# First-stage row sums and pooled context on VectorE, scatters and transposes moved

## The diff under test

Row sums (`hc @ w1`) leave TensorE: VectorE multiplies x1 by a broadcast row of w1 and sums in the same instruction. The pooled context leaves it too: TensorE spreads the softmax weights over all partitions with two small products, and VectorE multiplies them into the transposed x1 and sums, four times a step. The weights' lower halves go from GpSimd to VectorE, and ScalarE makes the upper half in one instruction instead of two. GpSimd's four scatters of a step are parted around the first normalisation, for a pair one step later. The transposes of x2 go near the end of TensorE's step, and the router works on pair i-4, so that the pipeline has one step more.

```diff
-        s_ps = bank(5)[:, 2 * P:2 * P + 2]
-        pc_ps, hc_ps = bank(5)[:, 2 * P + 8:2 * P + 10], bank(5)[:, 2 * P + 16:2 * P + 20]
+        p_ps = bank(5)[:, 0:2 * P].rearrange("p (s n) -> p s n", s=2)
...
+        prod = a.take(W2)
+        w1row = a.take(D)
+        vsel = qT[0:2, 0:2 * P].rearrange("p (s n) -> p s n", s=2)
...
-        STEPS = range(-1, NP + 3)
+        STEPS = range(-1, NP + 4)
...
-            def unit_lo(u):
-                pool.wait_ge(whi_s, u + 1)
-                g.tensor_tensor(wall[:, u, 1, :], stage[u % 4], wall[:, u, 0, :], ALU.subtract).then_inc(wlo_s, 1)
-
-            for i in range(-1, NP + 5):
-                a, c, e = i, i - 2, i - 5
+            def scatter(e, s):
+                for k in range(TOPK):
+                    n = s * TOPK + k
+                    pool.indirect_dma_start(
+                        out=xs[:, :], out_offset=bass.IndirectOffsetOnAxis(ap=posr[:, e // 2 % 2, e % 2 * 4 + n:e % 2 * 4 + n + 1], axis=0),
+                        in_=xrow[e % 4][:, s, :], in_offset=None).then_inc(row_out[e % 4], 16)
+
+            for i in range(-1, NP + 6):
+                a, c, e = i, i - 2, i - 6
                 if real(e):
                     pool.wait_ge(posr_s, e // 2 + 1)
                     pool.wait_ge(xlo_s, e + 1)
-                    for s in range(2):
-                        for k in range(TOPK):
-                            n = s * TOPK + k
-                            pool.indirect_dma_start(
-                                out=xs[:, :], out_offset=bass.IndirectOffsetOnAxis(ap=posr[:, e // 2 % 2, e % 2 * 4 + n:e % 2 * 4 + n + 1], axis=0),
-                                in_=xrow[e % 4][:, s, :], in_offset=None).then_inc(row_out[e % 4], 16)
-                if i >= 0 and 2 * i < UNITS:
-                    unit_lo(2 * i)
+                    scatter(e, 0)
                 if real(a):
                     pool.wait_ge(gated_s, a + 1)
                     pool.wait_ge(x_in[a % 3], 16 * turn(a, 3) + 16)
                     wait(pool, x1_s, a)
                     g.tensor_tensor(x1pre, th, x_sb[a % 3], ALU.add).then_inc(addx_s, 1)
                     norm_pool(pool, mv1, mv1_s, nrm1, ve1_s, rs1_s, mr1_s, nb1_s, x1_s, a)
-                if i >= 0 and 2 * i + 1 < UNITS:
-                    unit_lo(2 * i + 1)
+                if real(e):
+                    scatter(e, 1)
...
-                s_.activation(stage[u % 4], stage[u % 4], ACT.Copy, scale=WSCALE).then_inc(wsc_s, 1)
-                act.wait_ge(wsc_s, u + 1)
-                s_.copy(wall[:, u, 0, :], stage[u % 4]).then_inc(whi_s, 1)
+                s_.activation(wall[:, u, 0, :], stage[u % 4], ACT.Copy, scale=WSCALE).then_inc(whi_s, 1)
...
-                    s_.activation(vdiag[:, :], ident[0:2, 0:2], ACT.Copy, scale=vinv[:, 0:1]).then_inc(vdiag_s, 1)
+                    s_.activation(vsel, ident[0:2, 0:2].unsqueeze(2).to_broadcast([2, 2, P]), ACT.Copy, scale=vinv[:, 0:1]).then_inc(vsel_s, 1)
...
-                    wait(act, hc_mm, a - 1)
+                    wait(act, dot_s, 2 * (a - 1))
+                    wait(act, x1T_mm, a - 1)
...
             for i in STEPS:
-                a, b, c, d = i, i - 1, i - 2, i - 3
+                a, b, c, d = i, i - 1, i - 2, i - 4
+                if real(b):
+                    dve.wait_ge(x1_s, b + 1)
+                    for s in range(2):
+                        v.scalar_tensor_tensor(out=two(prod)[:, s, :], in0=two(x1[b % 2])[:, s, :], scalar=1.0, in1=w1row,
+                                               op0=ALU.mult, op1=ALU.mult, accum_out=scol[:, s:s + 1]).then_inc(dot_s, 1)
...
+                for u in range(max(2 * i, 0), min(2 * i + 2, UNITS)):
+                    dve.wait_ge(whi_s, u + 1)
+                    v.scalar_tensor_tensor(out=wall[:, u, 1, :], in0=stage[u % 4], scalar=WSCALE, in1=wall[:, u, 0, :],
+                                           op0=ALU.mult, op1=ALU.subtract).then_inc(wlo_s, 1)
...
-                    v.tensor_copy(pcol[:, :], pc_ps).then_inc(pcol_s, 1)
...
-                    dve.wait_ge(hc_mm, b + 1)
-                    v.tensor_copy(hc[:, :], hc_ps).then_inc(hc_s, 1)
+                    dve.wait_ge(pc_mm, b + 1)
+                    for s in range(2):
+                        for ch in range(DC):
+                            k = ch * 2 + s
+                            last = v.scalar_tensor_tensor(out=prod[:, k * P:(k + 1) * P], in0=x1T[b % 2][:, k * P:(k + 1) * P], scalar=1.0,
+                                                          in1=p_ps[:, s, :], op0=ALU.mult, op1=ALU.mult, accum_out=hc[:, k:k + 1])
+                    last.then_inc(hc_s, 1)
...
-                if real(d):
-                    pe.wait_ge(xlo_s, d + 1)
-                    wait(pe, x2T_s, d)
-                    row = xrow[d % 4][:, :, 0:D].bitcast(F16)
-                    for s in range(2):
-                        for k in range(2 * DC):
-                            last = tr(x2T_ps[:, (k * 2 + s) * P:(k * 2 + s + 1) * P], row[:, s, k * P:(k + 1) * P], ident_h[:, :])
-                    last.then_inc(x2T_mm, 1)
...
-                            mm(sim_ps[:, s, :], part(qT, ch, s), part(cT_sb[b % 2], ch, s), start=ch == 0, stop=ch == DC - 1)
-                    for s in range(2):
-                        for ch in range(DC):
-                            last = mm(s_ps[:, s:s + 1], part(x1T[b % 2], ch, s), wsim_sb[:, 0, ch:ch + 1],
-                                      start=ch == 0, stop=ch == DC - 1)
+                            last = mm(sim_ps[:, s, :], part(qT, ch, s), part(cT_sb[b % 2], ch, s), start=ch == 0, stop=ch == DC - 1)
...
-                if real(d):
-                    pe.wait_ge(x2T_s, d + 1)
+                if real(e):
+                    pe.wait_ge(x2T_s, e + 1)
                     pe.wait_ge(rw_s, 2)
+                    wait(pe, lg_s, e)
                     wait(pe, bpw_s, min(a + 1, NP))
-                    wait(pe, count_s, d // 2)
+                    wait(pe, count_s, e // 2)
...
-                    pe.wait_ge(vdiag_s, b + 1)
-                    mm(pc_ps, erow[:, :], vdiag[:, :], start=True, stop=True).then_inc(pc_mm, 1)
-                if real(d) and d % 2:
-                    h = d // 2
+                    pe.wait_ge(vsel_s, b + 1)
+                    for s in range(2):
+                        last = mm(p_ps[:, s, :], vsel[:, s, :], erow[:, :], start=True, stop=True)
+                    last.then_inc(pc_mm, 1)
...
+                if real(d):
+                    pe.wait_ge(xlo_s, d + 1)
+                    wait(pe, x2T_s, d)
+                    row = xrow[d % 4][:, :, 0:D].bitcast(F16)
+                    for s in range(2):
+                        for k in range(2 * DC):
+                            last = tr(x2T_ps[:, (k * 2 + s) * P:(k * 2 + s + 1) * P], row[:, s, k * P:(k + 1) * P], ident_h[:, :])
+                    last.then_inc(x2T_mm, 1)
...
-                if real(b):
-                    pe.wait_ge(pcol_s, b + 1)
-                    for s in range(2):
-                        for ch in range(DC):
-                            last = mm(hc_ps[:, ch * 2 + s:ch * 2 + s + 1], two(x1[b % 2])[:, s, ch * P:(ch + 1) * P],
-                                      pcol[:, s:s + 1], start=True, stop=True)
-                    last.then_inc(hc_mm, 1)
```

More of the change, by code:

```diff
@@ L70, in two, with build @@
     return ap.rearrange("p (s n) -> p s n", s=2)
-def build(nc, x, ctxt, xT, cT, Bw, CwT, gwT, gate_b, log_decay, w_sim, b_sim, W_qv, b_qv, rwT, ebias, wunits,
+def build(nc, x, ctxt, xT, cT, Bw, CwT, gwT, gate_b, log_decay, w_sim, w_sim1, b_sim, W_qv, b_qv, rwT, ebias, wunits,
           c_ident, c_tri, c_iota8, c_iotap, c_jrow, c_ereg, c_third, out, xs, ys, x2d, x2Td):
@@ L150, in build @@
         nvmax = sb("nvmax", [2, 1])
+        scol = sb("scol", [P, 2])
         vsum = sb("vsum", [2, 1])
@@ L153, in build @@
         erow = sb("erow", [2, P])
-        vdiag = sb("vdiag", [2, 2])
-        pcol = sb("pcol", [P, 2])
         hc = sb("hc", [P, 4])
@@ L258, in build @@
             "pool_k pow_s exp_s rw_s bias_s dk_s set_mm apow_s gm_s wplus_s pad_s")
-        wsc_s, whi_s, wlo_s = sems("wsc_s whi_s wlo_s")
-        bp_mm, gate_mm, x2T_mm, sim_mm, cum_mm, lg_mm, aT_mm, rank_mm, qv_mm, hq_mm, pc_mm, x1T_mm, hc_mm = sems(
-            "bp_mm gate_mm x2T_mm sim_mm cum_mm lg_mm aT_mm rank_mm qv_mm hq_mm pc_mm x1T_mm hc_mm")
+        whi_s, wlo_s = sems("whi_s wlo_s")
+        bp_mm, gate_mm, x2T_mm, sim_mm, cum_mm, lg_mm, aT_mm, rank_mm, qv_mm, hq_mm, pc_mm, x1T_mm = sems(
+            "bp_mm gate_mm x2T_mm sim_mm cum_mm lg_mm aT_mm rank_mm qv_mm hq_mm pc_mm x1T_mm")
         th_s, x2T_s, aexp_s, aT_s, verow_s, x1_s, hqT_s, x1T_s, x2_s, xhi_s, qT_s = sems(
             "th_s x2T_s aexp_s aT_s verow_s x1_s hqT_s x1T_s x2_s xhi_s qT_s")
+        dot_s = sem("dot_s")
         bpw_s, nsmax_s, vcol_s, gated_s, rinv_s, anorm_s, bn1_s, mv1_s, lg_s, m8_s, i8_s, idx_s, oh_s, ohb_s, xmeta_s = sems(
```

(41 more changed lines are left out.)

## What the kernel has to compute

```python
# block 1: gated decay scan
Bu_proj = (x @ B_w.T) @ C_w.T
x = layernorm(x + sigmoid(x @ gate_w.T + gate_b) * exclusive_scan(decay, Bu_proj))
# block 2: attention to the context hq, hc = x
Sim = (hc @ w1)[:, :, None] + (hq @ w2)[:, None, :] + einsum('bid,bjd->bij', hc * w3, hq) + b_sim
hq_hat = softmax(Sim, 2) @ hq
Batt = softmax(max(Sim, 2), 1)
hc_bar = einsum('bi,bid->bd', Batt, hc)          # the pooled context
x = layernorm(x + concat([hc, hq_hat, hc * hq_hat, hc * hc_bar]) @ W_qv + b_qv)
# block 3: top 2 of 8 experts (256 -> 512 -> 256, silu gated) and one shared expert
x = layernorm(x + moe(x) + shared(x))
```

## Baseline

| what | before |
|---|---|
| time, median of 3 runs | 1456.49 us |
| profiled execution | 1455.16 us |
| its span | 1453.2 us |
| TensorE matmul / weight load busy | 94% / 81% |
| VectorE, ScalarE, GpSimd busy | 52%, 45%, 42% |

### Profiler output for the unedited kernel

The page is one execution under the profiler, slowest core; times in us unless marked ns, Lnnn a source line. Parts: engine busy times, 40 slices in busy tenths (PEclk is TensorE's granted clock), DMA queues, the critical chain, the costliest instruction groups (busy, mean ns, idle before and its releaser), DMA issues.

```text
span 1453.2 us, 33376 instructions
## 1 busy us (share of the span) xinstructions
PE 1368.7 (94%) x10942; PEld 1172.5 (81%) x10943; DVE 758.8 (52%) x1869; ACT 647.5 (45%) x1157; POOL 609.8 (42%) x880
## 2 busy tenths in 40 slices
PE   2799999999999997789999999999999997999996
PEld 1588888888888886578888888888888886888885
DVE  3345454554555543445454545545454545776767
ACT  0466666666666553233333333333333333444443
POOL 0346676767767554402222222222222233444344
PEclk9799999999999997799999999999999998999998
DMA  7345554554544421323222222222222224555553
GB/s 205 96 134 155 154 169 158 160 163 153 173 158 135 130 87 67 124 67 72 71 65 66 65 69 63 67 63 67 65 67 67 65 78 160 171 163 176 167 161 123
DMA packets 200800, 167.89 MB, mean 116 GB/s; under 512 B 113852, under 2 KB 160578, under 8 KB 200706
## 3 DMA queue, kind: packets, MB, share of 16 engines
q1 hardware_dynamic: 179042, 122.74, 31.2%
q0 software_dynamic: 12960, 35.54, 6.4%
q10 hardware_dynamic: 8704, 8.39, 1.6%
HBM read 83.06 MB, written 64.91 MB: 102 GB/s over the span
## 4 chain that ended last, share of the span: by engine, by line
PE 58%; POOL 23%; issue 14%; DVE 2%; DMA 2%; SPq 1%; ACT 1%; POOLq 0%; DVEq 0%; ACTq 0%
PE ps L1124 36%; PE ps L1181 13%; POOL expert_rows L500 8%; PE ps L1142 5%; POOL wall L490 4%; POOL nrm L472 3%; POOL area L517 3%; POOL area L509 2%; POOL nrm L474 1%; POOL nrm L476 1%; POOL nrm L469 1%; PE ps L1017 1%; PE ps L1023 0%; DMA area<-in_wunits 0%; SPq L365 0%
## 5 line engine op out<-in xcount | busy, mean ns | idle before, releaser
L1124 PE MATMUL ps<-area,wall 128*128 128x256 f16 x4944 | 564.1, 274 | 12.8 <-DVE area L886 7.3
L1124 PEld LDWEIGHTS ps<-area,wall 128*128 (+1 forms) x4944 | 483.3, 98 | 77.8 <-issue 16.9
L1181 PE MATMUL ps<-wall,area 128*128 x1704 | 197.8, 273 | 4.4 <-issue 3.3
L931 DVE SCALAR_TENSOR_TENSOR area<-area,ps 128x1024 f32<-128x1024 f32 x71 | 86.7, 1221 | 196.8 <-ACT area L664 191.2
L1181 PEld LDWEIGHTS ps<-wall,area 128*128 128x128 f16 x1704 | 165.2, 98 | 28.2 <-issue 9.1
L532 POOL DMA_INDIRECT expert_out<-area,dest x142 | 138.0, 972 | 81.3 <-POOL dest L527 50.0
L527 POOL TENSOR_TENSOR dest<-second,area 128x2 uint32<-128x2 uint32 x71 | 14.0, 198 | 367.8 <-ACT area L660 333.9
L656 ACT CAST area<-area 128x1024 f16<-128x1024 f32 x71 | 74.2, 1045 | 207.0 <-DVE area L925 207.0
L500 POOL DMA_INDIRECT expert_rows<-area,posr x128 | 126.1, 985 | 36.7 <-issue 35.7
L664 ACT ACTIVATE area<-ps 128x1024 f32<-128x1024 f32 x71 | 72.6, 1023 | 140.9 <-PE ps L1124 140.9
L928 DVE TENSOR_TENSOR area<-area 128x1024 f16<-128x1024 f32 x71 | 87.0, 1225 | 80.1 <-ACT area L656 80.1
(11 more groups left out here) (158 smaller groups left out, 2076.0 us busy)
## 6 DMA issues: line engine op xcount, KB each, us to landing
area<-expert_out SPq DMA_DIRECT2D x64, 256.0 KB, 4.1
area<-in_wunits SPq DMA_DIRECT2D x54, 256.0 KB, 3.0
area<-in_xT SPq DMA_DIRECT2D x32, 256.0 KB, 2.9
area<-in_x SPq DMA_DIRECT2D x32, 256.0 KB, 2.7
area<-in_cT SPq DMA_DIRECT2D x32, 256.0 KB, 3.2
area<-in_ctxt SPq DMA_DIRECT2D x32, 256.0 KB, 3.0
x_rows<-area SPq DMA_DIRECT2D x32, 256.0 KB, 2.1
x_cols<-area SPq DMA_DIRECT2D x32, 256.0 KB
```

Of the source, the lines that this page charges most:

```text
L931: v.scalar_tensor_tensor(out=tthg, in0=tthg, scalar=1.0, in1=g_ps, op0=ALU.add, op1=ALU.mult).then_inc(thg_s, 1)
L1124: last = mm(acc_ps[:, hch * TR:(hch + 1) * TR], wunit(e, w * DC + ch, pw, hch * P, (hch + 1) * P), xT[:, at:at + TR], start=ch == 0 and k ...
L1181: last = mm(ty_ps[:, h, :], thT[c.slot(2)][:, pa, at:at + P], wdown(ec, hch, pw), start=hch == 0 and k == 0, stop=hch == HC - 1 and k == 2)
```

## Forecast, written ahead of the run

TensorE and GpSimd together set the 16.4 us step; afterwards TensorE's 14.7 us was to set it. 1.7 us over 32 steps gives 54, less about 4 for the added step: 50 us, so 1406 us, 8 in 10 between 1386 and 1430.

## On the chip

Change in run time: -0.97%.

The changed kernel takes 1441.87 us (median of 4 runs, 1440.57 to 1442.68) against 1456.45 us before (with a fourth run; 1454.77 to 1456.52): a ratio of 0.9903, 95% interval 0.989 to 0.9916. It is faster by 14.6 us, and 50 had been forecast. The profiled execution took 1441.73 us, its span is 1439.6 us.

A forecast was written before the change was run, and what follows sets the result against it.

The forecast's parts named there:

- 50 had been forecast: First stage: 32 steps, each 1.7 us shorter, give 54 us, less about 4 for the added pipeline step: 50 us.
- VectorE's added work, 11.8 us in all in a step of 14.7: VectorE, first stage: sums and halves add about 3.5 us a step to 8.3, in all 11.8, which still fits.
- strongest way to a slower kernel: VectorE's added 3.5 us in series before its statistics and products: step grows 0.3 us, kernel 1470 us; chance of slower 0.05.
- 14.7 us forecast: TensorE, first stage: without row and pooled sums its work sets the step at about 14.7 us, against 16.4 before.
- priced at 0.97 us each: TensorE: removed row sums and pooled sums save 0.97 us a step each, from weight loads of 10.7 us in 11 steps.
- 0.39 back, not 0.2: TensorE: a second broadcast product gives back about 0.2 us a step, estimated as a quarter of one removed group.
- 2.3 us of work left: GpSimd, first stage: loses two lower halves of 1.16 us, 2.3 a step, leaving its round at about 14.1 us.
- The estimates from the 480 ns product: VectorE: scaled from its 256-wide product's 480 ns, 0.7 us for 512 wide and 0.3 for 128; about 3.5 a step.
- 4 us guessed: Added pipeline step of the first stage: a drain step with little work costs about 4 us of the 54 won.
- the split of the scatters: GpSimd: four scatters stay, 0.99 us each, 1.3 with the gap; two now fill the wait between the normalisations.
- 1.7 us a step was forecast: First stage: TensorE's 14.7 us sets the step, 1.7 us less than before, over 32 steps.

## Looking back

### Why the prediction was wrong

- **Main cause of the outcome.** The change took about 1.2 us of work a step from TensorE, which had no gap before, but the step fell only from 16.46 to 16.04 us: TensorE now waits for VectorE and ScalarE. Its own step with the change is 15.01 us, so these waits took 1.03 us a step back. That is shown by leaving them out: with VectorE's added work cut down to stubs and ScalarE's upper halves moved behind its copy of x2, the step was 15.01 us, the kernel 1411.98 us, and the chain of waits held TensorE alone. The first of these edits without the second gave 15.56.

- **The step that failed: VectorE's added work, 11.8 us in all in a step of 14.7, "still fits, if most of it falls where VectorE waits for others".** The sum of busy time fitted (102.44 of 136 us), the order did not. On every second step VectorE's pooled sums, output weights, row sums and scaling follow each other without a pause (250.48 to 256.81 us, with the router's places ahead of them), and TensorE's scan waits 0.70 us for the last. With the row sums put behind the scaling, and nothing left out, the wait was gone, the step 15.71 us, and the ratio to the kernel before 0.9816 against 0.9903. With the row and pooled sums cut to 8 columns it was 15.56. The prediction's strongest way to a slower kernel named such a series, ahead of VectorE's statistics and products, and took it for unlikely.

- **Not foreseen: ScalarE's queue.** The prediction has no term for it, as ScalarE's work only shrank (87.40 to 85.94 of 136 us). TensorE needs the end of that queue, the copy of the transposed x2, for the router's product, and with its sums gone it gets there sooner. Before, too, the router's weight loads waited for the copy, 6.2 us in 11 steps, with other matmuls still in flight:

```profile
L1060 PEld LDWEIGHTS ps<-rw_hl,area 128*128 128x128 f16 x132 | 4.5, 96 | 7.2 <-ACT area L572 6.2 <-issue 1.0
```

After the change it was 7.7 us in 11 steps, and 14.5 in 12 once VectorE's added work was cut. With the upper halves put behind that copy, and nothing else, the step was 15.79 us and the ratio 0.9829; with the row sums late too, 0.9774.

- **Not foreseen: a scatter's landing.** The scatters of a pair go out one step later than before, in the step in which ScalarE refills their buffer. In three of twelve steps ScalarE's wait for the landing is in the chain, which makes 0.19 of the 16.04 us. With VectorE's added work cut, ScalarE no longer waits for a landing, so this is part of what that cut gave.

- **TensorE's own step: 14.7 us forecast, 15.01 measured.** The weight loads of the two groups had been priced at 0.97 us each; before, the pooled sums' matmuls take 0.82 us from their start to that of the next group (258.05 to 258.87), the row sums 0.81 (263.80 to 264.61). The broadcast products take 0.64 us (249.45 to 250.09) against 0.25 for the one before (257.01 to 257.26): 0.39 back, not 0.2. That nets 1.24 us. With 15.01 it puts TensorE's own step before at about 16.25 us (an estimate), 0.2 under the 16.46 measured, so TensorE didn't set it alone: the chain of waits of before runs from 230 to 300 us through GpSimd's queue only, and behind the last unit, without GpSimd's two halves, a step took 16.3.

- **GpSimd: 2.3 us of work left, and part came back.** Two lower halves ahead of VectorE's statistics raise GpSimd's wait for them, from 1.11 us to 2.15 in the run with row sums and upper halves both late, where GpSimd's round led the chain at 15.3 us in most steps. Where a lower half or a row sum meets GpSimd's element-wise work, both can be slower: the second of two row sums took 1.37 us instead of 0.42, the subtraction beside it 1.83 instead of 1.16. The Trainium skill, "SBUF — State Buffer", section "Who interferes with whom", says that a VectorE instruction with two SBUF inputs contends with a GpSimd instruction that reads SBUF; the trace agrees, with those numbers. Zeros written in place of the lower halves, which read nothing, brought GpSimd's addition from 1.70 us back to 1264 ns, the step to 15.77 and the ratio to 0.9844. The estimates from the 480 ns product (0.7 us a half) held no such meeting: a half took 1146 ns.

- **The end of the stage: 4 us guessed, 4.8 measured, for another reason.** The guess was a step of drain with little work. From the last pair's addition on GpSimd to the end of the execution it took 906.5 us before (546.68 to 1453.2) and 911.3 after (528.27 to 1439.6). The last lower half of x2 still came 21.4 us earlier (that addition 18.4), the first expert tile only 12.9. One pair more waits in GpSimd's queue, 16 scatters against 12, which takes 6.2 of that (21.4 less 15.2); and the products after TensorE's 7.24 us gap ran at a granted clock of 0.67 and took 7.94 us instead of 5.42, 2.5 more. That the sum came near the guess is luck.

- **Right:** the direction, that TensorE and GpSimd stood close together at the limit before, that TensorE's removed sums are worth time, and that the split of the scatters leaves GpSimd off TensorE's step once the other waits are gone. In numbers, 1.7 us a step was forecast and 0.42 came: of the 1.34 between 14.7 and 16.04, VectorE's added work took 0.48 (16.04 to 15.56), ScalarE's queue 0.55 (15.56 to 15.01), and the price of TensorE's own work 0.31. The shares depend on the order of the cuts, as the limits stand close together.

- **Open:** the parted and later scatters and the move of the lower halves were not undone alone. Two scatters between the normalisations stand in the chain of the changed kernel (232.10 to 234.14 us in one step), so putting them back could free part of the step as well; and whether TensorE's relief alone would have done as much is not shown.

### What to carry to other kernels

When work leaves the engine that sets a step, ask of every other engine not how busy it is but what stands in its queue ahead of the one result that the relieved engine will want sooner, and walk the loop through all queues with the new durations. New work in an in-order queue belongs behind the instruction that another engine waits for: the same row sums a place later, at no cost in work, were worth 12.7 us, where leaving out nearly all of them and of the pooled sums gave 14.6. When several loops lie within half a microsecond, each fix shows the next, so a floor is best measured with the suspects cut away together.

### What the runs showed that was not expected

- The row sums late and the upper halves late gain 12.7 and 10.8 us alone and 18.8 together, less than the sum: GpSimd's round comes next, with a scatter's landing of up to 5.41 us now and then ahead of ScalarE's reuse of its buffer.
- Each sum within a VectorE product is followed by an instruction that reads the sum out, 81 ns in the mean for the row sums.
- An earlier end of a stage left TensorE idle for 7.24 us further on, and the lower granted clock after it (0.67 in the mean over 8 us) gave back 2.5 us.
